# Ranks of the router spread over steps 2 to 8, first-layer FFN chunks in pairs

### What is the reference?

```python
h = _L0_tok_ref(x, W, delta, token_indices)                     # W with 64 rows adapted, then W[x]
h = h + _L0_attn_ref(_layernorm(h), Wx, Wg, bg, Wo, A, Dp)
h = h + _L0_ffn_ref(_layernorm(h), Wr, br, W1, b1, W2, b2)

# attn:  B, C, bias = split(x @ Wx);  gate = sigmoid(x @ Wg + bg)
#        d = softplus(bias[..., :, None] + B[..., None, :])
#        state = exp(d * A) * state + d * d          (over time)
#        y = einsum('blhn,bln->blh', states, C);  out = ((y + x * Dp) * gate) @ Wo
# ffn:   logits = x @ Wr + br;  weights, idx = top_k(logits, 128), in the order of the tokens
#        x[idx] += softmax(weights) * (gelu(x[idx] @ W1 + b1) @ W2 + b2)
```

### What was edited?

Four things change. The ranks take steps 2 to 8, one group in each of steps 2 to 7 and two in step 8, whose end also has the sums; everything behind them moves four steps back (one-hot matrices in step 9, indices in step 10, gather of the rows in step 11). The eight W1 chunks then run in pairs in steps 13, 15, 17 and 19, where they ran in steps 9, 10, 12, 13, 15, 16, 18 and 19; their copies with the bias move from steps 11, 14, 17 and 20 to 14, 16, 18 and 20. The Gelu (step 20) and the W2 chunks (steps 21 to 28) keep their steps, and all buffers keep their slots. ScalarE copies B and C with one instruction of 128x256 where it had two of 128x128. The router's dot product is another fused form (`scalar_tensor_tensor` with an accumulated output), after which an instruction of its own adds the bias.

```diff
-FX_STEP = 7
+RANKS = {2: (0, 1), 3: (1, 2), 4: (2, 3), 5: (3, 4), 6: (4, 5), 7: (5, 6), 8: (6, 8)}
+SUM_STEP = 8
+FX_STEP = SUM_STEP + 3
 
 def chunk_step(c):
-    return FX_STEP + 2 + c + min(c // 2, HALF // 2)
+    return FX_STEP + 2 + 2 * (c // 2) if c < HALF else FX_STEP + 2 + c
...
-        br_raw, cs, db_raw = sb("b_raw", [N, L]), sb("c_now", [N, 2, L]), sb("db_raw", [P, DM])
+        bc, db_raw = sb("b_and_c", [N, 3, L]), sb("db_raw", [P, DM])
+        br_raw, cs = bc[:, 0, :], [bc[:, 1, :], bc[:, 2, :]]
...
-                                act.activation(br_raw[:, cols], ps_p[:, 0:P], ACT.Copy)
-                                act.activation(cs[:, (b + 1) % 2, cols], ps_p[:, P:2 * P], ACT.Copy)
+                                c = 1 + (b + 1) % 2
+                                act.activation(bc[:, 0:c + 1:c, cols], ps_p[:, 0:2 * P].rearrange("p (a n) -> p a n", n=P), ACT.Copy)
...
-                        if h == chunk_step(HALF) - 1:
+                        if h == chunk_step(HALF - 1) + 1:
                             wait(act, s_hc, HALF // 2 * (b - 1))
                             act.activation(hid[:, :, :], hid[:, :, :], ACT.Gelu).then_inc(s_gelu, 1)
...
-                        if h == 4:
+                        if h == SUM_STEP:
                             wait(pe, s_es, b - 1)
...
-                        if h == 5:
+                        if h == SUM_STEP + 1:
                             wait(pe, s_rv, b - 1)
...
-            RANKS = [(0, 2), (2, 5), (5, 8)]
...
-                if 2 <= step <= 4:
+                if step in RANKS:
                     junk = one_hot[:, :, :].rearrange("p t c -> p (t c)")
-                    for t in range(*RANKS[step - 2]):
+                    for t in range(*RANKS[step]):
...
-                if step == 4:
+                if step == SUM_STEP:
...
-                if step == 5:
+                if step == SUM_STEP + 1:
...
-                if step == 6:
+                if step == SUM_STEP + 2:
...
-                                dve.tensor_tensor_reduce(out=one_hot[:, 0:4, :].rearrange("p t c -> p (t c)"), in0=x2[:, q, :], in1=wr_row[:, :], scale=1.0,
-                                                         scalar=br_c, op0=ALU.mult, op1=ALU.add,
-                                                         accum_out=logit[:, t:t + 1]).then_inc(s_lg, 1)
+                                dve.scalar_tensor_tensor(one_hot[:, 0:4, :].rearrange("p t c -> p (t c)"), x2[:, q, :], 1.0, wr_row[:, :],
+                                                         ALU.mult, ALU.mult, accum_out=dot[:, t:t + 1]).then_inc(s_dot, 1)
+                                wait(dve, s_dot, n + 1)
+                                dve.tensor_scalar(logit[:, t:t + 1], dot[:, t:t + 1], br_c, None, ALU.add).then_inc(s_lg, 1)
```

More of the change, by code:

```diff
@@ L137, in build @@
         stats2, mv2, rstd2 = sb("stats2", [P, 2, 6]), sb("mv2", [P, 2, 2]), sb("rstd2", [P, 2])
-        logit = sb("logit", [P, TILES])
+        logit, dot = sb("logit", [P, TILES]), sb("dot", [P, TILES])
         rank = sb("rank", [P, 8, TILES])
@@ L190, in build @@
         s_wo, s_h1, s_st2, s_mv2, s_ln2, s_rs2 = sem("wo_done"), sem("h1_ready"), sem("stats2_ready"), sem("mv2_ready"), sem("lnv2_ready"), sem("rstd2_ready")
-        s_x2, s_lg, s_base = sem("x2_ready"), sem("logit_ready"), sem("base_ready")
+        s_x2, s_dot, s_lg, s_base = sem("x2_ready"), sem("dot_ready"), sem("logit_ready"), sem("base_ready")
         s_store = [sem("store_even"), sem("store_odd")]
@@ L643, in contract @@
                         last = pe.matmul(ps_y[BLK * q:BLK * q + BLK, P * j:P * j + P],
-                                         cs[:, c % 2, BLK * k:BLK * k + BLK],
+                                         cs[c % 2][:, BLK * k:BLK * k + BLK],
                                          x[:, g % 2, :, BLK * k:BLK * k + BLK], start=True, stop=True,
@@ L1031, in one @@
                         wait(dve, s_pe, TILES * (b + 2))
-                        dve.tensor_reduce(unsafe[:, 0:1], br_raw[:, :], axis=AX.X, op=ALU.max,
+                        dve.tensor_reduce(unsafe[:, 0:1], br_raw, axis=AX.X, op=ALU.max,
                                           apply_absolute_value=True).then_inc(s_mx, 1)
```

### Where does the old version spend its time?

How to read it: one execution, slowest core, us unless ns; L and a number is a source line. 1 busy time by engine, 2 the same in 40 slices (tenths; PEclk the granted TensorE clock), 3 DMA queues, 4 the chain that set the end, 5 groups by cost and what they waited for, 6 DMA issues and landing times.

```text
span 1814.3 us, 26071 instructions
## 1 busy us (share of the span) xinstructions
PE 1336.1 (74%) x9282; PEld 931.6 (51%) x9282; DVE 1423.4 (78%) x1958; ACT 1351.1 (74%) x1985; POOL 604.2 (33%) x427
## 2 busy tenths in 40 slices
PE   1867758776698669885898669885999557837635
PEld 1645536553576347653675347643775246426332
DVE  6447779998997998888897888888897889873340
ACT  0479999997699869996799859995899859912101
POOL 3332115543343434433334333433352213222200
PEclk9988869987899869996899769996999678959858
DMA  3332113333265524553265424553365215425614
GB/s 118 128 94 70 47 49 120 124 117 106 66 202 152 163 71 151 169 175 108 77 189 167 159 70 138 171 163 111 102 201 164 88 37 165 154 85 181 203 48 127
DMA packets 140681, 228.09 MB, mean 126 GB/s; under 512 B 18244, under 2 KB 51524, under 8 KB 140520
## 3 DMA queue, kind: packets, MB, share of 16 engines
q1 hardware_dynamic: 128436, 205.02, 35.0%
q0 software_dynamic: 12080, 21.15, 4.5%
HBM read 156.74 MB, written 86.11 MB: 134 GB/s over the span
## 4 chain that ended last, share of the span: by engine, by line
DVE 30%; ACT 26%; PE 21%; issue 19%; DMA 2%; POOL 1%; DVEq 0%; ACTq 0%; SPq 0%; POOLq 0%
DVE states L911 10%; ACT decay L455 6%; ACT u L498 6%; ACT u L507 5%; PE ps_t L613 4%; PE ps_b L613 3%; PE ps_p L613 3%; DVE one_hot L869 3%; DVE one_hot L866 2%; PE ps_f L756 2%; PE ps_z L632 2%; DVE picked L936 2%; DVE one_hot L872 2%; PE ps_y L643 2%; ACT xt_hi L518 1%
## 5 line engine op out<-in xcount | busy, mean ns | idle before, releaser
L911 DVE TENSOR_TENSOR_SCAN states<-decay,states 128x1024 f32<-128x1024 f32 x256 | 616.6, 2408 | 29.3 <-ACT decay L455 29.3
L498 ACT ACTIVATE u<-ps_z 128x1024 f32<-128x1024 f32 x256 | 260.2, 1016 | 48.5 <-PE ps_z L632 45.0
L455 ACT ACTIVATE decay<-u,a_t 128x1024 f32<-128x1024 f32 x256 | 293.2, 1145 | 0.0
L632 PE MATMUL ps_z<-db_parts,head_sel 64*128 64x512 f32 x512 | 147.8, 573 | 181.4 <-ACT u L498 147.6
L409 POOL TENSOR_TENSOR q_xd<-q_xd,y 128x512 f32<-128x512 f32 x64 | 104.8, 1637 | 503.1 <-DMA q_xd<-skip 418.7
L507 ACT ACTIVATE u<-u 128x1024 f32<-128x1024 f32 x256 | 270.1, 1055 | 0.3
L449 ACT ACTIVATE states<-u 128x1024 f32<-128x1024 f32 x256 | 270.1, 1055 | 0.0
L643 PE MATMUL ps_y<-states,c_now 128*32 128x128 f32 x4096 | 162.9, 308 | 57.0 <-DVE picked L936 43.9
L632 PEld LDWEIGHTS ps_z<-db_parts,head_sel 64*128 64x128 f32 x512 | 54.3, 209 | 270.4 <-ACT u L498 190.0
L399 POOL TENSOR_TENSOR xn<-xn,dp_row 128x512 f32<-128x512 f32 x64 | 98.3, 1536 | 233.4 <-PE ps_x L662 232.9
L643 PEld LDWEIGHTS ps_y<-states,c_now 128*32 128x32 f32 x4096 | 122.4, 123 | 102.1 <-issue 77.4
(11 more groups left out here) (167 smaller groups left out, 2816.7 us busy)
## 6 DMA issues: line engine op xcount, KB each, us to landing
ffn_w<-W SPq DMA_DIRECT2D x128, 512.0 KB, 4.3
embedded<-emb SPq DMA_DIRECT2D x64, 256.0 KB, 3.5
skip<-xn SPq DMA_DIRECT2D x64, 256.0 KB, 2.7
gates<-gate SPq DMA_DIRECT2D x64, 256.0 KB, 4.2
q_xd<-skip SPq DMA_DIRECT2D x64, 256.0 KB, 3.6
q_gate<-gates SPq DMA_DIRECT2D x64, 256.0 KB, 4.5
q_h<-embedded SPq DMA_DIRECT2D x64, 256.0 KB, 2.8
normed<-x SPq DMA_DIRECT2D x64, 256.0 KB, 4.4
```

What stands on the lines that cost most here:

```text
L455: act.activation(a[:, h % ASLOTS, :], u[:, h % USLOTS, :], ACT.Exp, scale=a_t[:, h:h + 1]).then_inc(s_a, 1)
L498: act.activation(now, z, ACT.Exp).then_inc(s_zr, 1)
L632: pe.matmul(ps_z[:, half, :], head_sel[low:low + 2 * H, h:h + 1].broadcast_to([2 * H, P]), db_parts[low:low + 2 * H, :], start=False, stop ...
L911: dve.tensor_tensor_scan(s, a[:, h % ASLOTS, :], s, 0.0, ALU.mult, ALU.add).then_inc(s_scan, 1)
```

### How fast was the old version?

| | us |
|---|---|
| median of 3 runs | 1809.03 (1808.13 to 1810.55) |
| profiled execution | 1816.09, span 1814.3 |
| VectorE busy | 1423.4 (78%) |
| ScalarE busy | 1351.1 (74%) |
| TensorE matmul busy | 1336.1 (74%) |
| GpSimd busy | 604.2 (33%) |
| chain that ended last | VectorE 30%, ScalarE 26%, TensorE 21%, issue 19% |

### Did it help?

The kernel now needs 0.78% less time.

| | before | after |
|---|---|---|
| median, us | 1808.58 (1806.59 to 1810.55, 4 runs) | 1795.2 (1791.16 to 1796.52, 4 runs) |
| ratio after/before | | 0.9922, 95% interval 0.9905 to 0.9939 |
| profiled execution, us | 1816.09, span 1814.3 | 1796.08, span 1794.3 |
| mean granted TensorE clock | 0.849 | 0.855 |

The ratio is worth 14 us.

The account below looks back on a forecast made before the run. VectorE was taken to bound steps 2 to 5, ScalarE with TensorE beside it steps 7 to 16. Ranks give 7 us, pairs cost 3: net 4 us in six passes, 24 us, so 1785 us, range 1760 to 1813.

Parts of the forecast that it names:

- VectorE bounds steps 2 to 5 and not the steps behind: Full pass: VectorE busy 26.1 of 27 us in steps 2 to 5; ScalarE bounds steps 7 to 16, 53.6 of 55.
- 12 us given back before the statistics of step 5: Stretch ending with step 5: five of eight rank groups leave, 12 us of VectorE work, nearly all shortening it.
- the stretch from the statistics of step 5 to those of step 11 would grow by 5 us: Moved rank work lands where VectorE idles some 8 us; 34.0 us stretch grows about 5 us, step 8 above all.
- the forecast had 7: Ranks' net gain in each pass: about 7 us given back after the later stretch grows.
- a higher clock in steps 2 to 6: Moving the ranks starves TensorE less, which should hold its clock higher; no size given for the rise.
- strongest way to a slower end: TensorE, held at step 8's end for the sums, starts steps 9 to 19 late: 4 us a pass lost, 1830 us.
- the pairs cost 3 us a pass on TensorE: Steps 13 to 19: 2.1 us of W1 chunks a step instead of some 1.4, costing 3 us a pass.
- busy 97%: TensorE's load, read from steps 7 to 16 (53.1 of 55 us) and applied to steps 13 to 19.
- six passes would gain 4 us each, and the last two passes nothing: Net 4 us in each of six full passes, 24 us; the two last passes left as they are.
- the two small forms make no difference: Merged copy of B and C and other dot product: within half a microsecond a pass of each other.

### Why was the prediction right in direction and too large in size?

The forecast was 1785 us in a range of 1760 to 1813, 24 us faster; 1795.2 us was measured, 14 us faster by the ratio of 0.9922. Stretches are read below on the instruction `decay`, which ScalarE runs once in each of the 32 steps of a pass: decay k stands in its step k + 1. A full pass has all four parts of the work (scan, projections of the next sequence, gating of the last, router and FFN); there are five.

**Main cause.** The router's ranks left a stretch in which VectorE was busy throughout and ScalarE idled. Before, VectorE was busy 34.6 of the 35.7 us of steps 2 to 6, and ScalarE only 18.1. With the ranks one group a step, those steps take 24.2 us. In the five full passes, decays 0 to 8 take 12.9 us less, and 6.8 us of that come back between decays 8 and 12, where the work now stands and VectorE is busy throughout too. The pairs of W1 chunks then take another 3.2 us in steps 13 to 20. With only the W1 chunks moved into pairs, and the ranks as before, it took 1842.9 us against 1810.5, ratio 1.0168; with the ranks spread as well, but without the two small forms, it took 1797.2 us in the same session. So with the pairs in place the ranks spread over steps 2 to 8 (the late ranks) gain some 45 us, and the pairs alone cost 30 us; in this schedule the chunks stand behind the gather of the rows, so later ranks push them back.

**That VectorE bounds steps 2 to 5 and not the steps behind: right.** The estimate was 12 us given back before the statistics of step 5. Decays 0 to 5 took 11.0 us less (41.0 to 30.0), and the three behind them another 1.9 us less. Moving one group of ranks from step 8 back to step 2 agrees: decays 0 to 5 took 2.0 us more, decays 8 to 12 took 2.1 us less, and the time stayed (ratio 0.9916 against 0.9922). From step 2 to step 13 VectorE is now busy 66.4 of 67.9 us in the pass read, which leaves 1.5 us to gain by moving its work about in there. The Trainium skill, page Perfetto Trace Analysis, section Optimization Strategy, says that a kernel whose most-contended engine changes over time can gain from interleaving its regimes; this trace agrees for the ranks, with 12.9 us against 6.8 us.

**That the stretch from the statistics of step 5 to those of step 11 would grow by 5 us: right.** It grew from 32.4 to 37.3 us in the mean of the full passes, and decays 5 to 12 from 39.9 to 44.8 us, 4.9 us in both; 1.9 us less up to decay 8 and 6.8 us more behind it make it up. So the ranks gave back 6.1 us a pass where the forecast had 7. TensorE, held less, also got a higher clock in steps 2 to 6, as forecast: 0.79 granted where it was 0.69. TensorE's idle time of 5.8 us for the sum in step 8 looks like the cause but isn't: with the sum a step later TensorE waited 4.0 us for another result of VectorE's same step, VectorE waited 2.2 us for the sum, and the kernel was slower, 1804.7 us. The forecast had named this hold as its strongest way to a slower end; it did not come.

**That the pairs cost 3 us a pass on TensorE: right in size for a full pass, with a second part missed.** 3.2 us were measured, 3.6 us with the pairs alone. The forecast took TensorE as busy 97% in these steps, from a row of steps 7 to 16; over decays 12 to 20 it was 88%. With half of the W1 product left out the stretch of decays 12 to 20 fell from 51.8 to 49.8 us, so TensorE's work is 2.0 us of it. The other 1.1 us fits ScalarE's work: a fourth group of its copies of the W1 product (`hid`) stands in those steps where there were three, 4.5 us where it was 3.4. The Trainium skill, page Perfetto Trace Analysis, section Identifying the Most-Contended Engine, says that TensorE's matmul busy share is no good measure of its headroom. Here it read 88% before in that stretch (42.9 of 48.6 us) and 90% after (47.3 of 52.3 us), while the run with less work for TensorE showed what it cost; the trace agrees.

**That six passes would gain 4 us each, and the last two passes nothing: this step failed.** Only five passes have all four parts; they gained 3.4 us each, 17.1 us. The sixth pass with scan and FFN has no projections for a next sequence, so its steps are shorter, and there the same change costs 2.4 us: 17.1 us come back by decay 8 (53.0 to 35.9), but 10.7 us are paid by decay 12 and 8.6 us by decay 20. The pairs alone cost that pass 5.8 us. With its short steps the first pairs stand 8 us apart where they are 12.5 and 10.5 us apart in a full pass, and two loads of 512 KB issued together land too late: TensorE waited 2.3 us for one pair, and that pair then took 5.5 instead of 3.8 us. With those loads cut short the pair neither waited nor took longer, and decays 12 to 20 of that pass took 47.8 instead of 51.4 us, while in the five full passes they stayed at 51.7. The two last passes weren't neutral either: the pairs alone cost them 8.4 us, and with the late ranks on top they were 10.7 us shorter again. The start, which the forecast left out, gave 3.1 us; it went with the two small forms.

**That the two small forms make no difference: right.** With both taken back the ratio was 0.9924 against 0.9922, although with the new form the dot product's instruction fell from a mean of 1197 to 833 ns.

**What stays open.** The stretches of the two traces add up to 20 us and the timed runs to 14 us; the profiled execution of the kernel before was 5.5 us over its longest timed run, and I can't say which of the stretches carried that. In 17 later runs the kernel before took 1804.5 to 1817.0 us, so its profiled execution lies inside its own scatter. The 8 us that the pairs alone cost the last two passes go with waits of TensorE for W1 weights in the first of them, 8.1 us where there was none before. With most of those bytes left out of the changed kernel its last two passes took 8.2 us less; in the kernel with the pairs alone that wasn't tried.

### What carries over to other kernels?

Spread a burst of one engine's work only as far as that engine has idle time, and count the idle time in the new stretch first: here 12.9 us left and 6.8 us came back, and a further move inside the stretch that had filled up gave nothing. What the move pushes behind it has a price of its own; measure it alone (here 30 us), since it can be larger than the net gain. Size the first and last passes of a pipeline apart from the full ones: a schedule by steps assumes a length of step, and where parts are missing, loads that had time enough in a full pass land late.

### What did the runs show of the hardware that I had not expected?

With the fused multiply-reduce the dot product's instruction of 128x512 took 1197 ns in the mean, with `scalar_tensor_tensor` 833 ns. The medians are 752 and 693 ns: 40 of 64 ran in 750 ns and the other 24 in 1.7 to 3.5 us, and with the new form 54 of 64 ran in 690 ns and ten in 1.4 to 1.7 us. What held those back wasn't looked into. The 364 ns less in the mean, 64 times, and a second instruction of 214 ns for the bias made the group 9.5 us less busy and the kernel no faster. In the sixth pass a pair of chunks took 5.5 us after a wait of 2.3 us and 3.8 us without it; the granted clock was 0.70 while the first of them ran and 1.00 while the second did. Over decays 12 to 20 of that pass it was 0.87, in a full pass 0.98.
